# One projection for q, k and v, two more rows in a ring of convolution inputs, and one mask product for two blocks

## The chip, the cores and the metric

The program runs on all 8 cores of one Trainium2 chip: two cores for each of the four images, each with half of the 128 channels of the convolution's output and of everything behind it. No core waits for another. Each core has five engines with instruction streams of their own that meet only at semaphores: TensorE (PE; its weight loads are listed as PEld), VectorE (DVE), ScalarE (ACT), GpSimd (POOL), and SyncE (SP), which issues the transfers. PE writes its products to PSUM, 8 banks of 128 partitions by 512 words; ACT and DVE read them there. The metric is device microseconds of the slowest core; the times shown are three runs and their median.

## The reference, cut to what matters

The first layer is where the change lies. One image is 64 by 64 pixels of 128 channels.

```python
c1 = conv_same(elu(x), W1, b1)                  # 3x3, 128 -> 128
c2 = conv_same(c1, W2, b2)                      # 3x3, 128 -> 256
a, b = split(c2, 2, axis=-1)
c3 = a * sigmoid(b)
f = c3.reshape(B, N, C)                         # N = 4096 tokens, C = 128
q = f @ Wq + bq;  k = f @ Wk + bk               # 4 columns each
v = f @ Wv + bv                                 # 16 columns
dot = einsum('bnd,bmd->bnm', q, k) / 4
dot = dot - (1 - mask) * 1e10                   # mask: strictly lower triangle
dot = dot - max(dot, axis=-1)
e = exp(dot) * mask
atten = einsum('bnm,bmd->bnd', e / (sum(e) + 1e-10), v)
x = x + c3 + tile(atten, 8) @ W3 + b3
```

A second layer follows: a layer norm, linear attention, another norm, a choice of 8 tokens for each of 64 experts and two expert products with about 17 MB of weights. The change doesn't touch it.

## The kernel before, in words

The 4096 tokens are worked in 8 groups of 512 (8 rows of pixels). For each group the first convolution (`c1`) and the two halves of the second (`c2b`, `c2a`) are made on PE by a Winograd-like form over the width: pairs of pixels, four forms (`FORMS`), each number as a high and a low part in the fast 32-bit format (F32R), so three products per form and row offset, each of 128 by 256. The forms of `c1` stand in a ring `cp` of 32 rows, four groups. A `c2` product of one row offset reads 8 neighbouring rows of the ring; where these run over its end, `rows` in `c2` splits the product into one of 7 rows (224 columns) and one of 1 row (32 columns) with the same weights (L705).

Attention for a group `g` then goes so. `qkv` projects with two full-precision products of 128 by 512, one for q (L763) and one for k (L765); each has its values in four copies of 32 rows, and k's spare rows carry v. ACT reads each bank twice: a value (`qv`, `kv`) and the value rounded to F32R (`qh`, `kh`) (L1119 to L1130). `stack` on DVE makes, from value and rounded value, rows that are high parts in some copies and low parts in others (`qst` L1351, `kst` L1354), so that one F32R product of q's and k's rows gives the full sum of four partial products. `v_turn` transposes `kv` on PE in four 128x128 pieces (L853), and DVE copies v out.

The scores are made twice. `max` products (L779, 512 columns a piece) are reduced on DVE to row maxima (L1374). `negmax` gathers them, puts them into spare columns of `dg`, `fold` turns `dg` on PE, DVE adds the result to `qv` (L1395), ACT rounds that (`foldhigh`, L1138), DVE makes `qm` of it (L1405). The `exp` products use `qm` (L801), so the maximum is already subtracted; blocks on the diagonal get a mask by a further product with the identity as one operand (L804). ACT takes the exponential from the bank into `ex` (L1148), and `values` multiplies it with v in batches of four blocks (L828). Three blocks of a group share the diagonal's banks: one has its bank alone, two (384 and 128 columns) share one, the last has 256 columns.

The order is written out by a planner (`plan`): each attention step of `attention_steps` has a weight in `SLACK`, and the convolution's steps of three products each are dealt out between them so that each group's gate is done before its `qkv`. Every engine walks the same list and takes the steps that concern it, strictly in order; SP does so for the loads. Five PSUM banks serve the attention as a ring: each use gets the bank that has been longest free by a count of uses, `HOLD` adding to that count, and PE waits for the last reader of the bank's former use. Two more banks serve the convolution, and one the attention's sums.

At the start POOL clears a few border columns, then makes the forms of the second convolution's weights (`w2_forms`, L415 to L419) when these have landed. The step `ready` prepares small constants on DVE (L1285 to L1287) before the first `qkv`.

Of the kernel before, what the change touches and what calls it, by code (L numbers as in the profile page):

```python
# [26 lines left out]
F32 = mybir.dt.float32  # L27
# [33 lines left out]
VROW = DK + 1  # L61
# [27 lines left out]
COPY_AT = 1  # L89

PLACES = {"qkv": 0.125, "stack": 0.2, "v": 0.425, "stats": 0.6, "ct": 0.725, "z": 0.75,
# [8 lines left out]
HOLD = {"q": 2, "k": 2, "v": 0, "fold": 1, "mh0": 1, "mh1": 1, "ct": 0, "gram": 3, "zt": 0}  # L100

SLACK = {"negmax": 0.805, "fold": 0.637, "foldhigh": 0.541, "copy": 0.952, "foldq": 0.595, "mix": 0.397,
# [3 lines left out]
K_ID, K_NQ, K_NK, K_DEN, K_POW, K_END = 0, 128, 129, 130, 131, 135  # L106
# [30 lines left out]
def attention_steps():  # L137
# [4 lines left out]
    out += [("negmax", 0), ("fold", 0), ("foldhigh", 0)]  # L142
# [7 lines left out]
    for g in range(GROUPS):  # L150
        if g:
            beside[g][COPY_AT + 1].append(("mix", g - 1))
        later = {"qkv": g + 2, "stack": g + 2, "v": g + 2, "ct": g}
        for name, part in PLACES.items():
            if 0 <= later.get(name, g - 1) < GROUPS:
                place(g, part, (name, later.get(name, g - 1)))

    for g in range(1, GROUPS):
# [7 lines left out]
        for n, name in enumerate(("negmax", "fold", "foldhigh", "foldq")):  # L166
# [97 lines left out]
def program(nc, x_cm, x_nat, w1, w2, wqkv, columns, w3, b3, gate_wt,  # L264
# [4 lines left out]
    uses = {"qkv": ("q", "k"), "v": ("v",), "fold": ("fold",), "mix": ("mh0", "mh1"), "ct": ("ct",),  # L269
# [24 lines left out]
    with ctx:  # L294
# [11 lines left out]
        wa = sb("wa", [128, CONV_SLOTS, EQ, HID], c=ring)  # L306
        ring.close()
# [6 lines left out]
        cp = sb("cp", [128, 2, RING, FORMS, PAIRS_W], F32R, c=convctx)  # L314
# [25 lines left out]
        identr = sb("identr", [128, 128], F32R)  # L340
        maskr = sb("maskr", [128, 2, 128], F32R)
        wqs = sb("wqs", [128, 2, 128])
        w3s = sb("w3s", [128, C + 1])
        b3s = sb("b3s", [128, C])
        qv = sb("qv", [128, 2, GT])
        qh = sb("qh", [128, GT], F32R)
        kv = sb("kv", [128, GT])
        kh = sb("kh", [128, GT], F32R)
# [6 lines left out]
        fh = sb("fh", [128, GT], F32R)  # L355
        mpart = sb("mpart", [128, 2, NT, GROUPS])
        nm = sb("nm", [128, NT])
        dg = sb("dg", [128, NT, 128])
# [14 lines left out]
        hs = sb("hs", [128, HID], c=tail)  # L373
# [15 lines left out]
        w1f = qv[:, :, :].rearrange("p a n -> p (a n)")[:, 0:TAPS * 2 * C].rearrange("p (y f c) -> p y f c", y=TAPS, f=2)  # L389
        w2f = ex[:, :, :].rearrange("p a n -> p (a n)")[:, 0:TAPS * 4 * C].rearrange("p (y f c) -> p y f c", y=TAPS, f=2)  # L390
# [10 lines left out]
        def x_forms(g):  # L401

            return cp[:, :, RING - GR - 2:RING] if g == 1 else xp
# [33 lines left out]
        s_zero, s_set, s_setp, s_seta = (semaphore(n) for n in ("zeroed", "setup_dve", "setup_pool", "setup_act"))  # L437

# [19 lines left out]
        q_val, q_high, q_st = (signal(n) for n in ("q_value", "q_high", "q_stacked"))  # L458
        k_val, k_high, k_st = (signal(n) for n in ("k_value", "k_high", "k_stacked"))
# [4 lines left out]
        fold_sum, fold_high, qm_out = (signal(n) for n in ("fold_sum", "fold_high", "q_with_max"))  # L464
# [18 lines left out]
        readers = {"q": q_high, "k": k_high, "v": v_out, "fold": fold_sum, "mh0": t_half, "mh1": t_out,  # L483
# [96 lines left out]
        def _(sp):  # L580
# [4 lines left out]
            def load_small():  # L585
# [6 lines left out]
                sp.dma_start(wqs[:, :, :], wqkv).then_inc(s_b, 16)  # L592
# [81 lines left out]
        def _(pe):  # L674
# [7 lines left out]
            def ready():  # L682

                pe.wait_ge(s_set, 1)
                pe.wait_ge(s_seta, 1)

# [1174 lines left out]
```

## Time and profile before

| | |
|---|---|
| Three runs | 402.19, 404.23 and 404.60 us; median 404.23 us |
| The profiled execution | 404.09 us |
| Its slowest core (5): span from first to last instruction | 402.1 us; the other cores 397.1 to 401.1 us |
| Busy in that span | PE 350.7, PEld 257.1, DVE 271.2, ACT 177.9, POOL 129.5 us |
| Mean granted TensorE clock of core 5 | 0.968 |

Between the span and the execution's time lie 2.0 us. All rows are of core 5. Times in a timeline are microseconds from the span's start; a row may merge several instructions of one kind, and then its length runs from the first start to the last end. PE's products are pipelined: what one costs PE is best read from the distance between starts, not from its own length. A full-precision product is listed as two instructions.

### The profile page before, as it was taken

To read this page: it belongs to the slowest core of one execution; us is meant where nothing else is said; L and a number is where in the kernel's file an instruction comes from. 1 tells how busy PE (TensorE), PEld (TensorE's weight loads), DVE (VectorE), ACT (ScalarE), POOL (GpSimd) and SP (SyncE) were. 2 spreads that over 40 slices of the span, in tenths; PEclk is the share of its full clock that TensorE was granted. 3 is DMA by queue.
4 is the path that set the end of the run, shared out by engine and by line. 5 is a ranking of instruction groups with operands and counts; after the bars stand their busy time and mean duration, and the time that the engine had idled before them with its cause. 6 is when DMAs were issued, how large, how long until landed. Compare 5 with 4: busy or idle time off the path is not lost. (4 is left out here: it accounts for less than half of the span.)

```text
span 402.1 us, 6550 instructions; the slowest of 8 cores (397.1 to 402.1 us)
## 1 busy us (share of the span) xinstructions
PE 350.7 (87%) x2436; PEld 257.1 (64%) x2436; DVE 271.2 (67%) x612; ACT 177.9 (44%) x302; POOL 129.5 (32%) x146
## 2 busy tenths in 40 slices
PE   4656698899999999899999988989988886698995
PEld 2556588788988887686776754655633685376222
DVE  4999955584956967857958867979831248673023
ACT  3443426354425344445446536645678326722001
POOL 0464486777863353240230130110210017500000
PEclk9769899999999999999999999999999999889998
DMA  7510011100000000000000006906900069629902
GB/s 188 182 35 2 33 34 32 51 2 2 0 2 2 27 2 26 2 0 29 1 2 26 2 0 205 332 14 203 342 7 0 2 194 317 257 99 306 328 2 104
DMA packets 8031, 34.09 MB, mean 85 GB/s; under 512 B 1344, under 2 KB 1984, under 8 KB 4800
## 3 DMA queue, kind: packets, MB, share of 16 engines
q1 hardware_dynamic: 8000, 33.68, 25.7%
q8 instruction: 19, 0.31, 0.3%
q14 instruction: 12, 0.10, 0.1%
HBM read 32.62 MB, written 1.05 MB: 84 GB/s over the span
## 5 line engine op out<-in xcount | busy, mean ns | idle before, releaser
L1148 ACT ACTIVATE ex<-ps 128x512 f32<-128x512 f32 (+1 forms) x136 | 75.0, 587 | 63.3 <-PE ps L801 47.5
L705 PE MATMUL ps<-cp,w2s 128*128 128x256 f32 (+2 forms) x624 | 94.3, 288 | 6.0 <-issue 3.9
L1374 DVE TENSOR_REDUCE mpart<-ps 128x1 f32<-128x512 f32 (+2 forms) x144 | 86.1, 636 | 17.3 <-PE ps L779 16.8
L705 PEld LDWEIGHTS ps<-cp,w2s 128*128 128x128 f32 x624 | 85.2, 193 | 12.8 <-issue 7.5
L779 PE MATMUL ps<-kst,qst 128*128 128x512 f32 (+2 forms) x144 | 56.4, 407 | 0.4 <-ACT ex L1148 0.3
L801 PE MATMUL ps<-qm,kst 128*128 128x512 f32 (+2 forms) x144 | 53.3, 399 | 3.7 <-DVE qm L1405 2.9
L705 PE MATMUL ps<-xp,w1s 128*128 128x256 f32 (+1 forms) x252 | 39.3, 308 | 8.3 <-DVE xp L1310 6.7
L705 PEld LDWEIGHTS ps<-xp,w1s 128*128 128x128 f32 x252 | 35.3, 204 | 13.4 <-issue 7.5
L828 PE MATMUL ps<-ex,vs 128*17 128x512 f32 (+2 forms) x288 | 38.4, 562 | 3.5 <-ACT ex L1148 3.5
L801 PEld LDWEIGHTS ps<-qm,kst 128*128 128x128 f32 x144 | 26.4, 188 | 17.4 <-ACT ex L1148 8.5
L779 PEld LDWEIGHTS ps<-kst,qst 128*128 128x128 f32 x144 | 26.7, 188 | 16.1 <-ACT ex L1148 6.4
L1712 POOL TENSOR_TENSOR p<-p 128x256 f32<-128x256 f32 x24 | 21.2, 884 | 36.9 <-ACT p L1100 36.9
L1737 POOL TENSOR_SCALAR rs<-mv 128x4 f32<-128x4 f32 x8 | 1.8, 227 | 95.2 <-issue 85.3
L1100 ACT ACTIVATE p<-ps 128x512 f32<-128x512 f32 x24 | 14.3, 596 | 32.9 <-PE ps L705 28.7
L1724 POOL TENSOR_TENSOR c<-p 128x512 f32<-128x512 f32 x8 | 12.2, 1524 | 26.8 <-DVE p L1332 26.8
L1713 POOL TENSOR_TENSOR p<-p 128x256 f32<-128x256 f32 x24 | 19.3, 805 | 0.0
L1332 DVE SCALAR_TENSOR_TENSOR p<-ps,cols,p 128x512 f32<-128x512 f32 x16 | 11.9, 747 | 9.7 <-POOL p L1713 7.4
L408 POOL TENSOR_TENSOR z2t<-T 128x512 f32<-128x512 f32 x7 | 8.1, 1157 | 27.9 <-DVE T L1327 19.9
L828 PEld LDWEIGHTS ps<-ex,vs 128*17 128x17 f32 x288 | 5.0, 95 | 12.9 <-ACT ex L1148 7.6
L1310 DVE TENSOR_TENSOR xp<-zt,xp 128x1280 fp32r<-128x1280 f32 (+1 forms) x7 | 11.0, 1574 | 3.1 <-ACT xp L1091 3.1
L1413 DVE TENSOR_TENSOR xn<-ps,xn 128x512 f32<-128x512 f32 x8 | 5.5, 684 | 11.3 <-PE ps L853 11.3
L1178 ACT ACTIVATE z<-T,rs 128x128 f32<-128x128 f32 x25 | 10.5, 484 | 5.9 <-DVE rs L1534 5.9
(200 smaller groups left out, 596.6 us busy)
## 6 DMA issues: line engine op xcount, KB each, us to landing
wa<-in_f SPq DMA_DIRECT2D x11, 1024.0 KB, 14.0
late<-in_f SPq DMA_DIRECT2D x6, 1024.0 KB, 15.1
xn<-in_x_nat SPq DMA_DIRECT2D x8, 256.0 KB, 3.3
zt<-in_f SPq DMA_DIRECT2D x2, 1024.0 KB, 6.9
T<-in_f SPq DMA_DIRECT2D x2, 1024.0 KB, 6.5
z<-in_f SPq DMA_DIRECT2D x2, 1024.0 KB, 9.6
xi<-in_x_cm SPq DMA_DIRECT2D x6, 320.0 KB, 3.2
T<-in_w SPq DMA_DIRECT2D x1, 1152.0 KB, 10.1
```

The costliest lines, as they stand in the source:

```text
L705: mm = pe.matmul(acc[:, a, dst, :], w[:, wi, dy, form, lo:lo + C], x[:, xi_, src, form, :], start=(m == wi == xi_ == 0), stop=(m >= HALF - ...
L779: mm = pe.matmul(bank[:, 0:w], qst[:, g % 2, 128 * r:128 * r + 128], kst[:, GT * c:GT * c + w], start=True, stop=(c < g))
L801: mm = pe.matmul(bank[:, at:at + w], kst[:, 128 * i:128 * i + 128], qm[:, g % 2, q0:GT], start=True, stop=not diag)
L828: mm = pe.matmul(pvbank[QUAD * q:QUAD * q + VW, q0:GT], vs[:, i, :], e[:, at:at + w], start=(i < 4 and not (g == 0 and i > 0)), stop=(i >= ...
L1100: act.activation(mc, conv_bank((k, g, "sum")), ACT.Copy).then_inc(m_copied.sem, 1)
L1148: act.activation(ex[:, n % ESL, 0:w], ring(("exp", g, u))[:, 0:w], ACT.Exp).then_inc(e_out.sem, 1)
L1310: dve.tensor_tensor(x_forms(g)[:, 1, rows, :, :], vx[:, rows, :, :], x_forms(g)[:, 0, rows, :, :].bitcast(F32), ALU.subtract).then_inc(x_l ...
L1332: ins = dve.scalar_tensor_tensor(out=(sg if k == "c2b" else ya).rearrange("p (n a) -> p a n", a=2), in0=own, scalar=cols[:, col:col + 1], ...
L1374: dve.tensor_reduce(mpart[:, g % 2, r, c:c + 1], ring(st)[:, 0:w], AX.X, ALU.max).then_inc(smax.sem, 1)
L1712: pool_e.tensor_tensor(ms[:, 0:GT // 2], mc[:, 0:GT // 2], mc[:, GT // 2:], ALU.add)
L1713: pool_e.tensor_tensor(ms[:, GT // 2:], mc[:, 0:GT // 2], mc[:, GT // 2:], ALU.subtract).then_inc(m_added.sem, 1)
L1724: pool_e.tensor_tensor(c3[:, GT * g:GT * g + GT], ya, sg, ALU.mult).then_inc(c3_out.sem, 1)
```

## The change

- `qkv` makes one product (128 by 512) in place of two. Its bank holds four copies of q's 4 rows in partitions 0 to 31, four copies of k's with two rows of ones from partition 64, and two copies of v's 16 rows from partition 96. ACT reads the bank once (`qkh`): each row rounded and scaled by 0 or 1, so that only the rows that are to carry a low part have something to subtract. DVE's `stack` subtracts `qkh` from the bank plus bias: 32 partitions into `qst`, 64 partitions into `kst`.
- v is made by four F32R products of `kst` (stationary, 128 columns) with a selection matrix `vsel` of 16 columns, in place of four transposes; they wait for `kst`.
- `negmax` makes the maximum and its rounded form and puts high and low parts into two columns of `dg`; `fold`'s addition, `foldhigh` on ACT and the former `foldq` become one addition on DVE from the bank and `qst` into `qm` (32 partitions), one unit earlier in the list.
- `cp` has 34 rows: the first and the last row of the ring are kept twice, so a `c2` product never runs over the end. The row's copy is made by one more ACT and one more DVE instruction of 128 columns in two groups (`TWIN`).
- Two diagonal blocks that share a bank get their mask by one product.
- POOL clears `qst`, `qm` and `kst` at its start (6144 columns of 128 partitions); PE and DVE wait for that in `ready`, where DVE makes three small constants in place of one; ACT makes `vsel` in the setup.
- `stack` comes one unit after `qkv`, `HOLD` of the new bank is 4. A scratch tile of the weights and `hs` of the tail lie elsewhere.

The core of the diff:

```diff
-HOLD = {"q": 2, "k": 2, "v": 0, "fold": 1, ...}
+HOLD = {"qk": 4, "v": 0, "fold": 1, ...}
-        for n, name in enumerate(("negmax", "fold", "foldhigh", "foldq")):
+        for n, name in enumerate(("negmax", "fold", "foldq")):
...
+        TWIN = {RING // GR - 1: (GR - 1, 0), RING // GR: (0, RING + 1)}
...
                 def rows(dy):
                     r0, r1 = edges(g, dy)
-                    at = GR * g + dy - 1
-                    wrap = [r for r in range(r0 + 1, r1) if (at + r) % RING == 0]
-                    ends = [r0, *wrap, r1]
-                    return [(slice((at + a) % RING, (at + a) % RING + b - a), slice(a, b))
-                            for a, b in zip(ends, ends[1:])]
+                    at = ring_row(GR * g) + dy - 1
+                    return [(slice(at + r0, at + r1), slice(r0, r1))]
...
-                bank = ring_bank(("q", g))
-                pe.matmul(bank, wqs[:, 0, :], x, start=True, stop=True).then_inc(mmm.sem, 1)
-                bank = ring_bank(("k", g))
-                pe.matmul(bank, wqs[:, 1, :], x, start=True, stop=True).then_inc(mmm.sem, 1)
+                bank = ring_bank(("qk", g))
+                pe.matmul(bank, wqs[:, :], x, start=True, stop=True).then_inc(mmm.sem, 1)

             def v_turn(g):
-                pe.wait_ge(k_val.sem, k_val.at(g))
-                turn(("v", g), kv)
+                pe.wait_ge(k_st.sem, k_st.at(g))
+                bank = ring_bank(("v", g))
+                for t in range(NT):
+                    at = GT * g + 128 * t
+                    mm = pe.matmul(bank[:, DV * t:DV * t + DV], kst[:, at:at + 128], vsel[:, :], start=True, stop=True)
+                mm.then_inc(mmm.sem, 1)
...
-                                   start=True, stop=not diag)
-                    if diag:
-                        mm = pe.matmul(bank[:, at:at + 128], identr[:, :], maskr[:, 1, :], start=False, stop=True)
+                                   start=(at == 0), stop=not diag, skip_group_check=diag)
                     at += w
+                if diag:
+                    n = len(score_units(g)[u])
+                    blocks = bank[:, :].rearrange("p (t c) -> p t c", c=128)[:, 0:3 * n - 2:3, :]
+                    mm = pe.matmul(blocks, identr[:, :], maskr[:, 1:2, :].broadcast_to([128, n, 128]), start=False,
+                                   stop=True, skip_group_check=True)
...
+                act.activation(qkh[:, :], ring(("qk", g)), ACT.Identity, scale=con[:, K_LOW:K_LOW + 1],
+                               bias=hb[:, 0:1]).then_inc(qk_high.sem, 1)
...
+                dve.scalar_tensor_tensor(out=qst[0:QUAD, g % 2, :], in0=bank[0:QUAD, :], scalar=hb[0:QUAD, 1:2],
+                                         in1=qkh[0:QUAD, :].bitcast(F32), op0=ALU.add,
+                                         op1=ALU.subtract).then_inc(q_st.sem, 1)
+                dve.scalar_tensor_tensor(out=kst[0:128 - KROW, GT * g:GT * g + GT], in0=bank[KROW:128, :],
+                                         scalar=hb[KROW:128, 1:2], in1=qkh[KROW:128, :].bitcast(F32), op0=ALU.add,
+                                         op1=ALU.subtract).then_inc(k_st.sem, 1)
...
+                dve.tensor_tensor(qm[0:QUAD, g % 2, :], ring(("fold", g))[0:QUAD, :], qst[0:QUAD, g % 2, :].bitcast(F32),
+                                  ALU.add).then_inc(qm_out.sem, 1)
...
+            for rows in (qst[:, :, :], qm[:, :, :], kst[:, :]):
+                ins = pool_e.memset(rows.bitcast(F32), 0.0)
+            ins.then_inc(s_rows, 1)
```

How the instructions move. First PE, in the second group's stretch of `exp` products, at the step that makes v of the fourth group (`cp,w2s` are products of the second convolution, `kst,qst` a `max` product). Before:

```order
L705 MATMUL ps<-cp,w2s 128x256 x3
L853 MATMUL ps<-con,kv 128x128 x4
L779 MATMUL ps<-kst,qst 128x512
L705 MATMUL ps<-cp,w2s 128x32
L705 MATMUL ps<-cp,w2s 128x224
```

The pair of the last two rows comes three times for a step of the convolution. With the change:

```order
L718 MATMUL ps<-cp,w2s 128x256 x3
L781 MATMUL ps<-vsel,kst 128x16 x4
L791 MATMUL ps<-kst,qst 128x512
L718 MATMUL ps<-cp,w2s 128x256 x3
L791 MATMUL ps<-kst,qst 128x512
```

Four transposes of 128 columns became four products of 16, and the six split products of a step became three whole ones.

Second DVE, from the last maxima of the seventh group to its `qm`. Before:

```order
L1374 TENSOR_REDUCE mpart<-ps 128x1 x2
L1383 TENSOR_REDUCE nm<-mpart 128x4
L1389 COPY dg<-nm 128x4x2
L1374 TENSOR_REDUCE mpart<-ps 128x1 x2
L1478 TENSOR_TENSOR G<-ps,G 128x128
L1395 TENSOR_TENSOR qv<-ps,qv 128x512
L1374 TENSOR_REDUCE mpart<-ps 128x1 x2
L1405 SCALAR_TENSOR_TENSOR qm<-fh,con,qv 128x512
```

With the change:

```order
L1381 TENSOR_REDUCE mpart<-ps 128x1 x2
L1390 TENSOR_REDUCE nm<-mpart 128x4
L1391 TENSOR_REDUCE nmh<-mpart 128x4
L1400 COPY dg<-nmh 128x4
L1401 TENSOR_TENSOR dg<-nm,nmh 128x4
L1381 TENSOR_REDUCE mpart<-ps 128x1 x2
L1481 TENSOR_TENSOR G<-ps,G 128x128
L1381 TENSOR_REDUCE mpart<-ps 128x1
L1408 TENSOR_TENSOR qm<-ps,qst 32x512
```

`qm` comes after three maxima instead of four, with no addition and no step of ACT between, and two small instructions stand ahead of `fold`.

Third ACT, at the projection of the fourth group of tokens (`ex` are exponentials, `asb` the copy of finished sums). Before:

```order
L1148 ACTIVATE ex<-ps 128x512
L1119 ACTIVATE qv<-ps,hb 128x512
L1124 ACTIVATE qh<-ps,hb 128x512
L1129 ACTIVATE kv<-ps,cols 128x512
L1130 ACTIVATE kh<-ps,cols 128x512
```

With the change, for the next group:

```order
L1116 ACTIVATE p<-ps 128x512
L1148 ACTIVATE ex<-ps 128x512 x2
L1137 ACTIVATE qkh<-ps,hb,con 128x512
L1158 ACTIVATE asb<-ps 128x512
L1148 ACTIVATE ex<-ps 128x512
```

One instruction stands where four stood.

## Rows read from the trace of the kernel before

**Rows 1.** Busy time of each engine by stretch; after a colon length, then busy (instructions), clock, DMA.

```profile
core 5: us, PE busy (x) PEld busy (x) DVE busy (x) ACT busy (x) POOL busy (x), PEclk, DMA share, GB/s
0.00:48.00 48.00, 27.95 (x130) 23.45 (x131) 42.20 (x52) 18.27 (x23) 19.63 (x25) 0.83 0.32 92
...
48.00:250.00 202.00, 190.96 (x1336) 155.68 (x1339) 146.02 (x299) 92.60 (x154) 89.04 (x91) 1.00 0.07 20
...
300.00:322.00 22.00, 19.16 (x132) 10.65 (x133) 4.66 (x19) 12.88 (x25) 0.82 (x1) 1.00 0.00 1
322.00:402.00 80.00, 66.02 (x571) 40.44 (x569) 37.46 (x138) 24.41 (x46) 14.51 (x22) 0.94 0.60 202
```

**Rows 2.** PE's waits: for whom, us in total, times, longest.

```profile
PE ps L801 <- DVE qm L1405: 2.9, 3, 1.1
PE ps L763 <- DVE hb L1287: 0.7, 1, 0.7
```

**Rows 3.** Timeline of PE at a projection; columns are start, length, engine, line, operation, count.

```profile
148.77 1.02 PE L763 MATMUL ps<-c,wqs 128*128 128x512 f32 x2
149.63 1.02 PE L765 MATMUL ps<-c,wqs 128*128 128x512 f32 x2
```

**Rows 4.** Timeline of PE, 129 to 133 us: v's transposes, split and whole steps.

```profile
129.77 0.60 PE L853 MATMUL ps<-con,kv 128*128 128x128 f32 x4
130.12 0.48 PE L779 MATMUL ps<-kst,qst 128*128 128x512 f32 x1
130.44 0.83 PE L705 MATMUL ps<-cp,w2s 128*128 128x32 f32 x6
131.10 0.40 PE L779 MATMUL ps<-kst,qst 128*128 128x512 f32 x1
...
132.24 0.52 PE L705 MATMUL ps<-cp,w2s 128*128 128x256 f32 x3
132.60 0.22 PE L779 MATMUL ps<-kst,qst 128*128 128x128 f32 x1
```

**Rows 5.** Timeline of PE at the bank of two diagonal blocks.

```profile
136.66 0.28 PE L801 MATMUL ps<-qm,kst 128*128 128x128 f32 x1
136.77 0.28 PE L804 MATMUL ps<-maskr,identr 128*128 128x128 f32 x1
136.97 1.05 PE L828 MATMUL ps<-ex,vs 128*17 128x512 f32 x8
```

**Rows 6.** Groups by line and shape, DVE and ACT: busy us, mean ns | idle before.

```profile
L1332 DVE SCALAR_TENSOR_TENSOR p<-ps,cols,p 128x512 f32<-128x512 f32 x16 | 11.9, 747 | 9.7 <-POOL p L1713 7.4 <-PE ps L705 1.3 <-issue 0.9
L1354 DVE SCALAR_TENSOR_TENSOR kst<-kh,con,kv 128x512 fp32r<-128x512 f32 x8 | 6.5, 806 | 0.8 <-ACT kh L1130 0.8
L1351 DVE SCALAR_TENSOR_TENSOR qst<-qh,con,qv 128x512 fp32r<-128x512 f32 x8 | 6.3, 787 | 5.6 <-ACT qh L1124 5.6
L1405 DVE SCALAR_TENSOR_TENSOR qm<-fh,con,qv 128x512 fp32r<-128x512 f32 x8 | 6.0, 747 | 2.0 <-ACT fh L1138 1.9
L1395 DVE TENSOR_TENSOR qv<-ps,qv 128x512 f32<-128x512 f32 x8 | 5.5, 688 | 4.5 <-PE ps L853 4.5
L1138 ACT ACTIVATE fh<-qv 128x512 fp32r<-128x512 f32 x8 | 5.0, 628 | 6.0 <-DVE qv L1395 6.0
L1389 DVE COPY dg<-nm 128x8 f32<-128x8 f32 x8 | 2.3, 293 | 0.3
L1478 DVE TENSOR_TENSOR G<-ps,G 128x128 f32<-128x128 f32 x7 | 2.0, 291 | 4.9 <-PE ps L861 4.7
L1056 ACT ACTIVATE identr<-con 128x128 fp32r<-128x128 f32 x1 | 0.3, 293 | 0.0
```

**Rows 7.** Timeline of ACT at the last projection.

```profile
243.31 0.69 ACT L1119 ACTIVATE qv<-ps,hb 128x512 f32<-128x512 f32 x1 [3.08 <-PE ps L763]
245.60 1.59 ACT L1148 ACTIVATE ex<-ps 128x512 f32<-128x512 f32 x3
```

**Rows 8.** Timeline of the start: DVE's clearing, its first step for x, POOL, ACT.

```profile
1.01 0.91 DVE L1235 MEMSET zt<- 128x1024 f32 x1 [1.01 <-PEq L1846]
8.99 0.49 DVE L1296 TENSOR_SCALAR T<-T 128x576 f32<-128x576 f32 x1 [1.98 <-ACT T L1081]
15.30 1.83 POOL L415 TENSOR_TENSOR ex<-T 128x768 f32<-128x768 f32 x1 [14.27 <-DMA zr<-in_masks]
...
24.36 1.47 ACT L1063 ACTIVATE w2s<-ex 128x1536 fp32r<-128x1536 f32 x1
```

More of the change, by code:

```diff
@@ L89 @@
 COPY_AT = 1
-PLACES = {"qkv": 0.125, "stack": 0.2, "v": 0.425, "stats": 0.6, "ct": 0.725, "z": 0.75,
+STACK_LATER = 1
+V_PLACE = 0.425
+PLACES = {"qkv": 0.125, "stats": 0.6, "ct": 0.725, "z": 0.75,
           "gram": 0.875}
@@ L141, in attention_steps @@
     out += [("max", 0, r, 0) for r in range(NT)]
-    out += [("negmax", 0), ("fold", 0), ("foldhigh", 0)]
+    out += [("negmax", 0), ("fold", 0)]
     out += [("foldq", 0)]
@@ L154, in attention_steps @@
         for name, part in PLACES.items():
-            if 0 <= later.get(name, g - 1) < GROUPS:
+            if name != "v" and 0 <= later.get(name, g - 1) < GROUPS:
                 place(g, part, (name, later.get(name, g - 1)))
+        if g + 2 < GROUPS:
+            at = min(int(len(beside[g]) * PLACES["qkv"]) + STACK_LATER, len(beside[g]) - 1)
+            beside[g][at].append(("stack", g + 2))
+            beside[g][max(at, int(len(beside[g]) * V_PLACE))].append(("v", g + 2))
     for g in range(1, GROUPS):
@@ L306, in program @@
         wa = sb("wa", [128, CONV_SLOTS, EQ, HID], c=ring)
+        hs = sb("hs", [128, HID], c=ring)
         ring.close()
@@ L1104, in high_c @@
                 act.wait_ge(c_forms_out.sem, c_forms_out.at(g))
-                at = GR * g % RING
+                if g in TWIN:
+                    row, twin = TWIN[g]
+                    act.activation(cp[:, 0, twin, :, :], vc[:, row, :, :], ACT.Copy)
+                at = ring_row(GR * g)
                 act.activation(cp[:, 0, at:at + GR, :, :], vc, ACT.Copy).then_inc(c_high.sem, 1)
@@ L1166, in _ @@
                       "exp_x": exp_x, "high_x": high_x, "copy_m": copy_m, "high_c": high_c, "tanh": tanh, "qkv": qkv,
-                      "foldhigh": foldhigh, "exp": exponentials,
+                      "exp": exponentials,
                       "copy": copy, "gram": turned}
@@ L1792 @@
     con[DV::QUAD, K_DEN] = 1.0
-    con[:, K_NQ] = np.where(i // QUAD % SPLIT == 1, -1.0, 0.0)
-    con[:, K_NK] = np.where(i // QUAD // SPLIT == 1, -1.0, 0.0)
+    for k in range(SPLIT * SPLIT):
+        con[DK * k:DK * k + DK, K_LOW] = k % SPLIT
+        con[KROW + DK * k:KROW + DK * k + DK, K_LOW] = k // SPLIT
+    con[:, K_SCALE] = np.where(i < QUAD, 0.25, 1.0)
+    for k in range(SPLIT):
+        con[VROW + DV * k:VROW + DV * k + DV, K_LOW] = k
+        rows = VROW - KROW + DV * k
+        con[rows:rows + DV, K_SEL:K_SEL + DV] = np.eye(DV)
     con[:, K_POW:K_POW + NT] = -0.5
```

133 lines of the change are left out of this document (59 added, 74 removed).

## The prediction

> **What bounds the kernel now.** I read the busy times by stretch first, then PE's waits, then PE's timeline inside the widest stretch, and last the groups of DVE and ACT and the start. By stretch [rows 1], the core has one engine that sets the pace for half its time: from 48 to 250 us PE is busy 190.96 of 202.00 us, 94.5%, at clock 1.00, while DVE has 146.02 and ACT 92.60. What is taken from PE there comes off the end, nearly one for one, as long as no other engine is pushed into its place. From 300 to 322 PE has 19.16 of 22. Before 48 DVE is the busy one (42.20 of 48.00); behind 322 stands the second layer, which the change leaves alone and which I take to move as one piece. PE's waits [rows 2] name what the change touches: 2.9 us in three waits for `qm`, and 0.7 us once for `ready`'s `hb`.
>
> **The second projection goes.** q's product starts at 148.77 and k's at 149.63 [rows 3]: one full-precision product of 512 columns costs PE 0.86 us. Eight go: 6.9 us.
>
> **The split products go.** Three products of 256 columns take 0.36 us (132.24 to 132.60); the three pairs of 32 and 224 columns take 0.66 (130.44 to 131.10) [rows 4]. Splitting costs 0.30 us a step, or 0.10 a product. By the formula in `rows`, in two of the eight groups one row offset runs over the end of the ring; it has four forms in each of the two halves of `c2`, so 2 x 4 x 2 = 16 steps of three pairs: 16 x 0.30 = 4.8 us.
>
> **One mask product goes** for each group, at the bank of two diagonal blocks: from 136.66 to 136.77 a product of 128 columns costs 0.11 us [rows 5], and 8 x 0.11 = 0.9 us. Together 12.6 us of PE's work, all but a few tenths of it before 250. Since PE is not busy for the whole of that stretch, I take nine tenths, 11.3 us; the ends are half of it (6.3) and all of it (12.6).
>
> **v.** Four transposes cost 0.35 us (129.77 to 130.12 [rows 4]). Four products of 16 columns are not in this trace. The nearest rows are the split products: the six pieces of 32 and 224 columns come 0.11 us apart on average, so narrow pieces there did not come cheap. Four by 0.11 is 0.44, against 0.35. I take no change; the ends are +0.7 us in all (8 x 0.09) and -2.8 us (the products cost nothing, 8 x 0.35). The Trainium skill (TensorE: Matmul & The Clock Gate, section Back-to-back issue gap) states about 60 cycles, or 25 ns, between products of 1 to 64 columns; an estimate by that page is 0.1 us for the four, which would make the sum smaller by some 2 us. The split pieces at 0.11 us do not show that.
>
> **The chain to `qm`.** Before, three products of DVE and ACT stood in a row behind `fold`: the addition at 688 ns, ACT's rounding at 628, and `qm` at 747 [rows 6]. Now one addition stands there. It reads PSUM as the addition did and has 512 columns, so I price it at 688 ns; no row here has that shape on 32 partitions, so I give nothing for the fewer partitions. The chain loses 628 + 747 = 1.4 us and gets two small instructions ahead of `fold`, at about the 0.29 of the copy into `dg` less what that copy itself shrinks by: 0.2 to 0.3. It ends some 1.2 us sooner in its own time, and the list has it one unit and one maximum earlier on DVE. The longest wait for `qm` was 1.1 us [rows 2], so two of the three should go entirely: -2.4 of 2.9 us. The bounds are -1.2 (DVE is late for other reasons) and -2.9.
>
> **DVE and ACT.** In `stack`, 787 + 806 ns become two instructions of one PSUM and one SBUF input, for which the nearest row is the 747 of L1332 [rows 6]: -0.1 us a group. With the addition gone and the small instructions added, DVE loses about 0.6 us a group. `stack` now waits for one step of ACT, not two; it stands one unit behind `qkv`, and what is queued behind it on DVE are the row maxima, which free the banks that PE writes next. Before, the waits ahead of `stack` and `kst` came to 5.6 and 0.8 us over eight groups [rows 6], so I expect no more after. ACT's four activations of a projection end 2.29 us after the first began (243.31 to 245.60 [rows 7]), with an `exp` queued behind them; one of 0.69 takes their place, 1.6 us less, and 0.63 less for `foldhigh`. ACT is not the bound before 250 (92.60 of 202), so this is worth something only where PE waits for the exponentials that free banks, behind the last projection: I take -1.0 us, with 0 and -2.0 as ends. The new bank is released by `kst` at once, without the reads of two banks, so I put no wait there.
>
> **What is added.** `ready` has two more small steps on DVE: taken at 0.15 each (half of the 291 to 293 ns of the small groups [rows 6], since they have a few columns only), 0.3 us, where PE already waited 0.7 [rows 2]. The twin rows are two instructions of 128 columns on ACT and two on DVE: 293 ns as L1056 on ACT and 291 as L1478 on DVE [rows 6], 1.2 us if all of it lay in PE's way; taken at 0.4, because only ACT's rounding and DVE's subtraction of the group's forms are delayed, and PE's next use of them is a step's distance off. `vsel`'s copy is one more small ACT step before 24.36. Together +0.7.
>
> **POOL's clearing.** POOL has nothing to do from its first small clears until 15.30, where the masks' transfer releases it [rows 8]. 6144 columns at DVE's rate for clearing, 0.91 us for 1024, take 5.5 us, begun about 1 us, ended by 6.5; at POOL's own rate with two inputs, 1.83 us for 768 columns, 14.6 us, ended at 15.6. The first hides it entirely, the second moves POOL by 0.3 us, and ACT takes the three forms only at 24.36. Priced at 0 on this count; POOL's idle time is the cover.
>
> **The sum.** -11.3 (PE) - 2.4 (`qm`) - 1.0 (ACT) + 0.7 (added) = -14.0 us. The profiled execution took 404.09 us, span 402.1 and 2.0 around it; that gives a span of 388.1 and **390 us**. The median of the three runs is 404.23, so the profiled execution stands for them.
>
> **The rivals.**
>
> *Half of PE's time is not realised.* The freed time is given back at DVE and POOL, which have the convolution's elementwise chain between the steps: DVE waited 7.4 us for POOL's `p` at L1332 [rows 6]. PE would then arrive earlier at the same wait. -6.3 - 1.2 + 0.7 = -6.8, or 397 us. Against it: DVE at 146.02 and POOL at 89.04 of 202 [rows 1] have slack, and the work of both falls or stays.
>
> *Narrow products cost next to nothing.* Then v gives back up to 2.8 us more, and the time is 387. For it: a 16-column moving operand has half of the narrowest piece in the trace. Against it: pieces with 32 columns did not come under 0.11 on average with their 224-column neighbours, and each needs its own stationary load of 128 columns. It is the page's rule above that would bring it about.
>
> *The clearing holds DVE up.* If POOL's clearing runs at the slow rate, to 15.6, and DVE's in-place step at 8.99 [rows 8] can't run beside it, DVE begins the first pixels 6.6 us later, in the stretch that DVE bounds: 397 us. The page SBUF — State Buffer of the Trainium skill, section Who interferes with whom, states that a two-port form of DVE and a GpSimd instruction block each other for a whole instruction. For it is only that DVE is the busy engine before 48 [rows 1]; in this trace no wide POOL instruction runs at that time, so nothing shows it. Against it: the fast rate has it over by 6.5.
>
> *Slower: the clock falls.* Every stretch of attention before had clock 1.00, even 300 to 322 with PE busy 87% of it [rows 1]; before 48, with PE at 27.95 of 48, it was 0.83, and behind 322, at 66.02 of 80, 0.94. If PE, with less to do, waits longer for the other engines and the clock goes to the lower of its two levels for a part of 250 to 322, PE's work there takes twice as long. In 300 to 322 alone that is 19.16 us more, 409 us. It decides from the point where over 14 us of PE's work are at the lower level. Against it: the waits I remove are PE's own, and the change leaves nothing for it to wait longer for.
>
> That the change doesn't do what it says can be left out: in the order of PE the transposes, split products and second projection are gone.
>
> **How the numbers follow.** Forecast 0.72, half of PE's time 0.14, narrow products nearly free 0.05, clearing 0.05, clock 0.04. The low end has all of PE's 12.6, all of `qm` 2.9, ACT's 2.0 and v's 2.8: -20.3, or 384. The high end is that of the two rivals at 397. A measurement of this kernel can tell some 1% from no change, 4 us: 400 to 408. Faster than that are the forecast and the first three rivals, less a little for mishaps that I don't see: 0.92. Slower is the clock, 0.04, and 0.04 is left for the same.
>
> **What would show it.** The projection as one pair of rows, 0.86 us to the next start; 16 steps of `c2` at 0.36 instead of 0.66; one mask product at the shared bank; PE's busy time in the attention down by about 12 us and its idle time about the same; the waits for `qm` near 0.5 us; ACT with one row a projection. If PE's idle time rises by what its work falls, the first rival holds. If DVE's first row after 8.99 comes late, the third. A v step well under 0.35 us shows the second. A clock under 1.00 between 48 and 322 shows the last. I am wrong in size if the split products cost less than 0.30 in other places, or if the new `qm` has a new wait behind the maxima ahead of it.

## The result, and the profile after

| | before | with the change |
|---|---|---|
| Runs beside each other | 14, median 403.87 us | 14, median 400.31 us (398.42 to 401.96) |
| Ratio of the runs, 95% interval | | 0.9924 [0.9907, 0.9942] |
| Profiled execution, span of the slowest core | 404.09 us, 402.1 (core 5) | 400.35 us, 398.4 (core 7) |
| Mean span of the eight cores | 399.1 us | 395.6 us |

The change makes the kernel 0.8% faster, some 3.5 us where 14 were forecast. 400.31 lies outside the range of 384 to 397.

The first view is the one of [rows 1], busy time by stretch, of the changed kernel's slowest core: length, then busy (instructions) of PE, PEld, DVE, ACT, POOL, the granted clock, the DMA's share.

```profile
0.00:48.00 48.00, 28.38 (x129) 24.15 (x130) 42.06 (x52) 18.39 (x24) 24.88 (x28) 0.79 0.34 91
48.00:250.00 202.00, 186.77 (x1280) 153.96 (x1280) 148.47 (x312) 77.69 (x127) 85.42 (x91) 0.97 0.07 22
300.00:322.00 22.00, 19.25 (x138) 12.75 (x139) 6.14 (x26) 9.95 (x19) 1.25 (x2) 1.00 0.05 10
```

In 48 to 250, where the clock had been 1.00, it is 0.97, and PE has lost only 4 us of busy time, in part since what runs at the lower clock counts for longer. What PE waits for between 84 and 192 us stands in the waits: whom for, us in total, times, longest. First the kernel before, its core 5:

```profile
PE ps L861 <- DVE zr L1450: 1.1, 1, 1.1
PE ps L705 <- DVE p L1332: 0.7, 1, 0.7
PE ps L853 <- DVE dg L1389: 0.7, 1, 0.7
PE ps L801 <- DVE mpart L1374: 0.4, 1, 0.4
PE ps L853 <- DVE mpart L1374: 0.3, 1, 0.3
```

Then the changed kernel, its core 7:

```profile
PE ps L813 <- DVE kst L1362: 2.6, 1, 2.6
PE ps L868 <- DVE dg L1401: 2.5, 1, 2.5
PE ps L781 <- DVE kst L1362: 1.5, 1, 1.5
PE ps L876 <- DVE zr L1453: 0.8, 1, 0.8
PE ps L791 <- DVE kst L1362: 0.6, 1, 0.6
```

3.2 us of waits have become 8.0, and three of them are new and long: an `exp` product for `kst` (L813), the first `fold` for `dg` (L868), and `v` for `kst` (L781). All three are waits for DVE.

The first of them in order of time is the `fold`. DVE's timeline around it, with start, length, line, tile and count:

```profile
87.47 0.68 DVE L1381 TENSOR_REDUCE mpart<-ps 128x1 f32<-128x512 f32 x1
88.17 0.75 DVE L1336 SCALAR_TENSOR_TENSOR p<-ps,cols,p 128x512 f32<-128x512 f32 x1
88.83 0.69 DVE L1346 TENSOR_TENSOR cp<-z2t,cp 128x128 fp32r<-128x128 f32 x1
89.45 1.75 DVE L1349 TENSOR_TENSOR cp<-z2t,cp 128x1024 fp32r<-128x1024 f32 x1
91.13 0.94 DVE L1490 TENSOR_SCALAR p<-p 128x512 f32<-128x512 f32 x1
91.99 0.15 DVE L1390 TENSOR_REDUCE nm<-mpart 128x4 f32<-128x4 f32 x1
...
92.58 0.15 DVE L1401 TENSOR_TENSOR dg<-nm,nmh 128x4 f32<-128x4 f32 x1
```

The last maximum (L1381) is done at 88.15; `negmax` (L1390 to L1401) could have followed. The planner, which has one attention step less there (`foldhigh`), deals out the convolution's steps otherwise, and puts the twin row, the subtraction of the forms and the tanh step (L1346, L1349, L1490) ahead of it. PE, whose products before it end near 90.3, stands until 92.79:

```profile
92.79 1.12 PE L868 MATMUL ps<-con,dg 128*128 128x128 f32 x4 [2.46 <-DVE dg L1401]
```

And behind the waits the clock goes. Busy times by stretches of 4 us, same columns as above:

```profile
88.00:92.00 4.00, 2.33 (x19) 2.05 (x17) 3.98 (x6) 1.12 (x2) 4.00 (x5) 1.00 0.00 0
92.00:96.00 4.00, 3.21 (x16) 3.21 (x17) 0.78 (x6) 0.00 (x0) 1.33 (x2) 0.57 0.00 0
...
180.00:184.00 4.00, 2.46 (x19) 2.05 (x17) 2.91 (x10) 0.60 (x1) 0.00 (x0) 1.00 0.04 6
184.00:188.00 4.00, 2.99 (x10) 2.61 (x11) 3.56 (x7) 1.72 (x3) 0.00 (x0) 0.57 0.20 61
```

With PE busy 2.33 of 4 us, the next 4 us are granted 0.57: some 3.4 us at 0.5, the lower of the two levels (1.2 for 2.4 GHz), which takes 1.7 us of PE's work. The same again at 184.

The long wait at 182 to 185 us has DVE's list behind it too:

```profile
180.95 0.16 DVE L1427 TENSOR_SCALAR rd<-ps 128x2 f32<-128x2 f32 x1 [1.94 <-PE ps L857]
...
182.78 0.74 DVE L1336 SCALAR_TENSOR_TENSOR p<-ps,cols,p 128x512 f32<-128x512 f32 x1
183.44 0.73 DVE L1359 SCALAR_TENSOR_TENSOR qst<-ps,hb,qkh 32x512 fp32r<-32x512 f32 x1
184.20 0.76 DVE L1362 SCALAR_TENSOR_TENSOR kst<-ps,hb,qkh 64x512 fp32r<-64x512 f32 x1
184.99 1.29 DVE L1381 TENSOR_REDUCE mpart<-ps 128x1 f32<-128x512 f32 x2
```

The sixth group's `stack` (L1359, L1362) stands behind `mix` (from L1427), for which DVE first waits 1.94 us, and ahead of maxima that PE's next banks hang on. Before, it stood behind two of those maxima.

For a sum I take the stretches between PE's first projection, its eight projections, and its last `exp` product, as the mean over the eight cores of a profile, and with them what the clock took (the sum over windows of 1 us of one minus the granted clock):

| us, mean of 8 cores | before | changed | four moves (f_four, below) |
|---|---|---|---|
| first `c2` product to first projection | 14.0 | 15.0 | 14.9 |
| first projection to last `exp` product | 256.4 | 251.3 | 243.5 |
| of it lost to the clock | 0.0 | 4.4 | 1.0 |
| last `exp` product to the end | 84.5 | 84.6 | 84.1 |

From the first projection to the last `exp` product the change won 5.1 us, and without what the clock took 9.5. PE's idle time in that stretch (all waits, mean of the cores) is 15.4 us before, 19.1 with the change and 14.5 with four moves.

While l_wrap, m_proj, n_hold and k_ready ran, half of the cores had a lower clock behind 320 us, those of the kernel before beside them too (median 410.0 us), so of these four only stretches up to the last `exp` product are used.

### The profile page after: what moved, and what is told of

The parts are those of the page before. It is cut to its first block and busy times, and to the rows that moved or that the text cites. A ratio compares the mean times of both kernels' runs of the same rounds, so it can differ in the third digit from the quotient of the medians.

```text
span 398.4 us, 6378 instructions; the slowest of 8 cores (393.0 to 398.4 us)
## 1 busy us (share of the span) xinstructions
PE 344.1 (86%) x2364; PEld 254.1 (64%) x2364; DVE 270.5 (68%) x624; ACT 161.2 (40%) x273; POOL 131.1 (33%) x149
## 3 DMA queue, kind: packets, MB, share of 16 engines
HBM read 32.57 MB, written 1.05 MB: 84 GB/s over the span
## 5 line engine op out<-in xcount | busy, mean ns | idle before, releaser
L1381 DVE TENSOR_REDUCE mpart<-ps 128x1 f32<-128x512 f32 (+2 forms) x144 | 86.2, 637 | 24.8 <-PE ps L791 23.8
L718 PE MATMUL ps<-cp,w2s 128*128 128x256 f32 (+1 forms) x576 | 93.7, 301 | 3.8 <-issue 2.5
L718 PEld LDWEIGHTS ps<-cp,w2s 128*128 128x128 f32 x576 | 83.9, 202 | 11.0 <-issue 6.3
L813 PE MATMUL ps<-qm,kst 128*128 128x512 f32 (+2 forms) x144 | 52.9, 400 | 4.8 <-DVE kst L1362 2.6
L718 PE MATMUL ps<-xp,w1s 128*128 128x256 f32 (+1 forms) x252 | 40.9, 315 | 7.7 <-DVE xp L1314 7.0
L718 PEld LDWEIGHTS ps<-xp,w1s 128*128 128x128 f32 x252 | 37.0, 213 | 12.7 <-issue 7.6
L813 PEld LDWEIGHTS ps<-qm,kst 128*128 128x128 f32 x144 | 26.2, 190 | 19.3 <-ACT ex L1148 8.5
L1116 ACT ACTIVATE p<-ps 128x512 f32<-128x512 f32 x24 | 14.3, 595 | 42.8 <-PE ps L718 42.8
L1336 DVE SCALAR_TENSOR_TENSOR p<-ps,cols,p 128x512 f32<-128x512 f32 x16 | 12.0, 748 | 11.5 <-PE ps L718 4.2
L1730 POOL TENSOR_TENSOR c<-p 128x512 f32<-128x512 f32 x8 | 10.5, 1307 | 26.2 <-DVE p L1336 26.2
```

Of the source, the lines that this page charges most:

```text
L718: mm = pe.matmul(acc[:, a, dst, :], w[:, wi, dy, form, lo:lo + C], x[:, xi_, src, form, :], start=(m == wi == xi_ == 0), stop=(m >= HALF - ...
L813: mm = pe.matmul(bank[:, at:at + w], kst[:, 128 * i:128 * i + 128], qm[:, g % 2, q0:GT], start=(at == 0), stop=not diag, skip_group_check= ...
L1116: act.activation(mc, conv_bank((k, g, "sum")), ACT.Copy).then_inc(m_copied.sem, 1)
L1336: ins = dve.scalar_tensor_tensor(out=(sg if k == "c2b" else ya).rearrange("p (n a) -> p a n", a=2), in0=own, scalar=cols[:, col:col + 1], ...
L1381: dve.tensor_reduce(mpart[:, g % 2, r, c:c + 1], ring(st)[:, 0:w], AX.X, ALU.max).then_inc(smax.sem, 1)
```

## Three waits, taken away one by one

**Theory 1:** the work taken from PE was worth what the forecast said, and went into three new waits for DVE and into falls of the clock behind them. **Theory 2:** PE's work had been cover for the chain of the convolution on DVE and POOL, and a wait that is taken away comes back at the next product. **Theory 3:** the clock falls there whatever PE waited for.

Each kernel moves steps in the planner's list and nothing else; PE's own list stays word for word the same, only DVE's differs. The edit, with one entry for each step that is moved and the step behind which it goes:

```diff
+MOVES = [(("negmax", 0), ("max", 0, 3, 0))]
...
-    assert n == len(conv)
+    for step, behind in MOVES: out.remove(step) or out.insert(out.index(behind) + 1, step)
```

**a_negmax** has this one. 

> The changed kernel with one thing moved: DVE does the first group's four small steps of negmax straight behind the last of its maxima, ahead of the forms' subtraction (0.7 and 1.8 us) and the tanh step (0.9 us); PE's list is the same. Theory 1 (the expected gain went into three new waits of PE for DVE and into falls of the clock behind them): PE's wait of 2.5 us at fold (L868 for dg) goes, and so does the fall of the clock that follows at 91 to 95 us (1.7 us): 3 to 4 us less, about 396.5 where the changed kernel has 400.3, ratio to the kernel before 0.981 to 0.985. Theory 2 (PE's removed work was only cover for the convolution's chain on DVE and POOL; a wait taken away comes back at the next convolution product): under 1 us, ratio 0.990 to 0.994, and PE waits for p or cp some 2 us more. Theory 3 (the clock falls where it does whatever PE waited): 2.5 us less, ratio 0.986, the fall near 92 us stays.

Measured 0.9834 [0.9803, 0.9864]: 0.9% under the changed kernel. The wait for `dg` near 90 us is gone from the waits; of it 1.1 us have come back as a wait for `p`, and no core has a fall of the clock between 88 and 100 us, where all eight had one. This is theory 1, with a small part of theory 2.

**b_stack2** has `(("stack", 2), ("max", 1, 1, 0))`. 

> The changed kernel with one thing moved: DVE stacks the fourth... third group's q and k (group 2) two maxima earlier, ahead of two additions, two maxima and the forms of x (together 3.4 us); PE's list is the same. Theory 1: PE's wait of 1.5 us for kst at the products that make v (L781) goes, and with it the fall at 106 to 112 us on those cores that show one there (1.7 us): 1.5 to 3.2 us less, about 397.5, ratio 0.984 to 0.988. Theory 2: under 0.7 us, ratio 0.990 to 0.994, the additions and forms of x that are now later hold PE up instead. Theory 3: 1.5 us less, the fall stays.

Measured 0.9932 [0.9906, 0.9957]: nothing gained. The wait at `v` went, but PE now waits longer at the second `fold`. PE's waits from 100 to 125 us on core 1, first in the changed kernel, then here:

```profile
PE ps L868 <- DVE dg L1401: 2.0, 1, 2.0
PE ps L781 <- DVE kst L1362: 1.5, 1, 1.5
```

```profile
PE ps L868 <- DVE dg L1401: 3.7, 1, 3.7
```

3.5 us became 3.7 in one piece. Core 1 has the longest second wait of the changed kernel; on the other seven it is 0 to 0.9 us, and here it is 3.7 on all eight. So the time came back, and somewhat more of it, as in theory 2: an order that served one of DVE's customers sooner served the next one later. The rows of core 1 show two of the 3.7 us: DVE waits 0.99 us for POOL's `p` ahead of L1336, and the copy of four columns into `dg` takes 1.14 us, where it takes 0.17 in the changed kernel. It ends with a step of POOL:

```profile
115.00 1.14 DVE L1400 COPY dg<-nmh 128x4 f32<-128x4 f32 x1
114.86 1.25 POOL L1735 TENSOR_TENSOR xn<-xn,b3s 128x512 f32<-128x512 f32 x1
```

The copy takes 1.14 us on all eight cores here and 1.14 to 1.15 in d_three. So what the move ran into is in part a meeting of DVE with POOL.

**c_stack5** has `(("stack", 5), ("max", 4, 1, 1))`. 

> The changed kernel with one thing moved: DVE stacks the sixth group's q and k (group 5) ahead of the mixing steps and the addition (2.5 us of work, and the wait for PE ahead of it), so that the bank of the projection is free earlier; PE's list is the same. Theory 1: the wait of 2.6 us of the exp product for kst (L813), whose bank it is, goes, and with it the fall of the clock at 183 to 187 us (1.7 us): 3 to 4.3 us less, about 396.5, ratio 0.980 to 0.985. Theory 2: under 1 us, ratio 0.990 to 0.994. Theory 3: 2.6 us less, ratio 0.986, the fall stays.

Measured 0.9819 [0.9793, 0.9844]: 1.05% under the changed kernel. The wait for `kst` at 182 us is gone, and so are the falls at 177 to 191 us, which seven of eight cores had. Theory 1.

**d_three** has all three. 

> The changed kernel with all three steps of DVE moved. Theory 1: the sum, 6.6 us of waits and 3.4 to 5.1 us of clock, 9 to 11 us less than the changed kernel: 389.5 to 391.5, ratio 0.964 to 0.970; the clock stays at 1.00 from 52 to 322 us on all cores, and what the forecast gave for the work of PE (11.3 us) is there. Theory 2: 397 to 400, ratio 0.984 to 0.992, with PE's waits for the convolution's p, cp and xp up by 4 us or more. Theory 3: 6.6 us less, 393.7, ratio 0.975, with clock falls on every core between 88 and 190 us.

Measured 0.9783 [0.9745, 0.9821], about 395, not 390: all eight cores still have a fall between 110 and 119 us, behind the 3.7 us wait that the second move makes.

## The waits' cost shown from the other side

**e_two** has the two moves that helped. 

> The changed kernel with two steps of DVE moved: the first group's negmax ahead of the forms' subtraction and the tanh step, and the sixth group's stack ahead of the mixing steps; PE's list is the same. Theory 1 (each wait counts with its own length and with the fall of the clock behind it): the gains of the two single moves (0.9 and 1.05%) add up: ratio to the kernel before 0.970 to 0.976, about 393 where the kernel before has 404; no fall of the clock near 92 and 184 us on any core. Theory 2 (the time comes back elsewhere): no better than the better of the two alone, 0.981 to 0.984.

Measured 0.9801 [0.9731, 0.9870], an interval too wide to tell. The stretch to the last `exp` product does: 246.5 us, for 251.3. The single moves had 248.9 and 248.7 there, so their gains of 2.4 and 2.6 us add up to 4.8, as theory 1 has it. No fall of the clock is left near 92 or 184 us; six of eight cores have one between 103 and 118, four of them behind the wait at `v`, cores 4 and 7 behind one of 2.0 us at the second `fold`.

**f_four** has those two and two more: `(("v", 2), ("max", 1, 3, 1))`, which moves PE's four products, and `(("low_c", 5), ("negmax", 1))`, which takes 1.7 us of DVE's work out of the way of the second `fold`. 

> The kernel with two moves, and two more: the products that make v of the third group stand four maxima later on PE, and DVE's subtraction of the sixth group's forms (1.7 us) comes behind the second group's negmax. Moving the stack earlier brought nothing, because DVE itself is behind from 100 to 116 us and the wait came back at the second fold. Theory 1, with that said: taking DVE's work away from in front of the second fold, and not only re-ordering it, removes PE's waits of 1.5 us (v) and 0.5 to 1.9 us (fold) and the fall of the clock that follows them between 106 and 119 us (1.7 us, up to 3.4): 2 to 4.5 us less than with two moves, ratio 0.962 to 0.968. Theory 2: DVE and POOL pace this stretch whatever the order; PE then waits for p at a product of the convolution: ratio as with two moves, 0.970 to 0.976.

Measured 0.9667 [0.9609, 0.9724], some 390 us: faster than the kernel before, and 2.6% under the changed kernel's ratio. The waits from 84 to 192 us, core 0:

```profile
PE ps L718 <- DVE p L1336: 1.1, 1, 1.1
PE ps L868 <- DVE dg L1401: 1.0, 1, 1.0
PE ps L813 <- DVE mpart L1381: 0.9, 1, 0.9
PE ps L876 <- DVE zr L1453: 0.8, 1, 0.8
PE ps L791 <- DVE kst L1362: 0.6, 1, 0.6
```

4.4 us for 8.0, none longer than 1.1, and from 67 to 322 us no core's clock is under 1.00. So 100 to 116 us was not paced by DVE as such: what it had to do ahead of the second `fold` was too much. Which of the two new moves brought how much is not shown, as they were not run apart.

**g_late_before** is the other way round: the kernel before, with `(("negmax", 0), ("tanh", 2))`. 

> The kernel before, with one thing moved: the first group's negmax on DVE comes behind the forms' subtraction (1.2 us) and the tanh step (0.95 us), as in the changed kernel; nothing else differs, and PE's list is the same. Theory 1: PE gets a wait of about 2 us at the first fold (L853 for dg, near 90 us) that was not there, and a fall of the clock right behind it (1.7 us) on every core: 3.5 to 4 us slower, ratio 1.008 to 1.011. Theory 3 (the wait costs its own length, and the clock falls for other reasons): 2 us, ratio 1.004 to 1.006, clock at 1.00 from 52 to 322 us. Theory 2: PE would have waited for the convolution's p behind it in any case: ratio 0.998 to 1.003.

Measured 1.0091 [1.0057, 1.0125]. PE gets the wait, and the clock falls behind it; on core 4, PE's timeline and the stretches by 4 us:

```profile
92.69 0.73 PE L853 MATMUL ps<-con,dg 128*128 128x128 f32 x4 [2.39 <-DVE dg L1389]
```

```profile
90.00:94.00 4.00, 1.61 (x11) 1.40 (x10) 3.15 (x5) 0.78 (x2) 3.98 (x5) 0.89 0.00 0
94.00:98.00 4.00, 4.00 (x26) 4.00 (x25) 1.43 (x3) 0.63 (x1) 0.39 (x1) 0.68 0.00 0
```

Seven of eight cores show the fall between 91 and 100 us. In the kernel before none did; nothing else of it was changed. From the first projection to the last `exp` product it takes 260.0 us for 256.4, 1.9 of them lost to the clock. Theory 3 is out: it is the wait that brings the fall. Not every wait does: core 6 had the wait here and kept its clock.

## What the removed work was worth

**h_wrap** puts the split products back, on the kernel with two moves; `rows` splits again at the ring's end. 

> The kernel with two moves, where the products of the second convolution are split at the ring's end again (48 pairs of 32 and 224 columns for 48 whole ones, as before the change); the ring keeps its 34 rows and their copies. If PE's work counts one to one where no wait hides it (the forecast's term): 4.8 us more than the kernel with two moves, ratio to the kernel before 0.982 to 0.987. If DVE paces 100 to 142 us, where the splits are, as the stack's move suggested: under 2 us more, ratio 0.973 to 0.978.

```diff
-                    at = ring_row(GR * g) + dy - 1
-                    return [(slice(at + r0, at + r1), slice(r0, r1))]
+                    at, ends = GR * g + dy - 1, [r0, *(r for r in range(r0 + 1, r1) if (GR * g + dy - 1 + r) % RING == 0), r1]
+                    return [(slice(ring_row(at + a), ring_row(at + a) + b - a), slice(a, b)) for a, b in zip(ends, ends[1:])]
```

Measured 0.9844 [0.9785, 0.9904] beside 0.9801: intervals that overlap. By stretches, 248.3 for 246.5 us; without the clock's share (1.3 lost in two moves' third-to-fourth stretch, 0.6 here) 1.2 more from the third to the fourth projection and 2.2 from the fourth to the fifth.

**l_wrap** does the same on the kernel with four moves. 

> The kernel with four moves, with the products of the second convolution split at the ring's end again (all 48 pairs). The same on the kernel with two moves cost 3.0 us, where the third and fourth groups' stretch had waits of PE that hid some of it. Theory 1 (PE's work counts in full where no wait is left): the projections of the third to fifth groups come 2.4 us farther apart in each of the two stretches, 4.8 us in all, ratio 0.976 to 0.980 (four moves 0.967). Rival (the splits cost less than the 0.30 us a step that the row at 130 us gave, or DVE still paces 94 to 116 us): 3 us, 2.1 of it in the later stretch, ratio 0.973 to 0.975.

Measured, without the clock's share: third to fourth projection 21.0 us for 19.7, fourth to fifth 28.5 for 26.4, 3.4 us in all: the rival's number. A step's three pairs take 0.67 us of starts here too (0.035 from a product of 32 columns to the one of 224 behind it and 0.188 from that to the next of 32, against 0.120 between whole ones), so the price of 0.30 was right, which the rival had doubted. But PE's wait of 1.0 us for the second `fold` stands between those steps, and is gone in l_wrap: of the first 2.4 us, 1.0 was cover.

**m_proj** makes each projection twice. 

> The kernel with four moves, where PE makes each projection twice into the same bank (the second product overwrites the first with the same values), which is the work of the projection that the change removed. Theory 1 (one to one): 8 x 0.86 = 6.9 us more, 0.017 in the ratio, 0.982 to 0.986. Rival (the projections of the first two groups and of the last two stand where PE waits for others, so that only four or five of eight are paid for): 3.4 to 4.3 us, ratio 0.975 to 0.978.

```diff
-                pe.matmul(bank, wqs[:, :], x, start=True, stop=True).then_inc(mmm.sem, 1)
+                [pe.matmul(bank, wqs[:, :], x, start=True, stop=True) for _ in range(2)][1].then_inc(mmm.sem, 1)
```

Measured 250.3 us for 243.5 from the first projection to the last `exp` product: 6.8, where 6.9 was the price. Without the clock's share, each of the seven stretches between projections grew by 0.5 to 1.1 us, and the last by 1.0. One to one.

**n_hold** has f_four's moves but for the sixth group's `stack`, and `HOLD` of `qk` 6 in place of 4. 

> The kernel with four moves, but the sixth group's stack stays where the change put it, behind the mixing steps; in its place the projection's bank counts as held two uses longer (6 in place of 4), so that the exp product gets another bank. If the wait of 2.6 us is one for the bank alone (theory 1): the wait of L813 for kst goes as with the stack's move, and the time is that of four moves, ratio 0.963 to 0.971. If DVE's lateness holds PE up by another way (the maxima queued behind stack): a wait of 1 to 2.6 us at a max or exp product near 180 us stays, ratio 0.972 to 0.978.

The `exp` product of L813 got another bank, and PE waited all the same, on core 2 from 84 to 192 us:

```profile
PE ps L791 <- DVE mpart L1381: 3.1, 1, 3.1
```

The sixth to seventh stretch was 33.8 us for 30.6, a fall of the clock on five of eight cores in it. So the wait was not one for that bank alone, as I had thought. `stack` and the maxima stand in one list behind `mix`, for which DVE waits, and the bank that PE took instead was released late too.

**k_ready** has four moves, and DVE does `ready`'s steps behind the first tanh step. 

> The kernel with four moves, where DVE does the steps of ready behind the first tanh step, in 2.0 us in which it was idle, in place of behind the addition that it was idle for. Theory 1 (the start's loss of 1 us against the kernel before is the small steps of ready, 1.0 us where 0.3 was forecast, in PE's way): PE's wait of 1.6 us for hb goes, the first projection comes about 1.4 us sooner, until it waits for c of POOL: ratio to the kernel before 0.961 to 0.966 where four moves have 0.967. Theory 2 (the addition that now stands behind ready is what PE waits for): same as four moves, 0.966 to 0.969.

```diff
-                      "ready": ready, "forms_c": forms_c, "tanh": gate_scale, ...
+                      "ready": lambda: None, "forms_c": forms_c, "tanh": lambda g: (gate_scale(g), ready() if g == 0 else None), ...
```

The first projection comes 13.8 us behind the first `c2` product, for 14.9; PE's wait for `hb` is gone and one of 0.2 for `c` has taken its place. The falls that three of eight cores had near 60 us in f_four are gone on all of them. Theory 1.

## Why the prediction was wrong

**Step that failed: "I put no wait there", and for `fold` that nothing but two small instructions came ahead of it.** The sum has no term for a new wait of PE. The runs showed three, of 2.5, 1.5 and 2.6 us, and falls of the clock behind them. "I expect no more after" held as it stands: DVE's idle time ahead of `stack` and `kst` was 1.6 and 0.3 us, for 5.6 and 0.8. But that is what DVE waits for, and not what PE waits for. I read in the order of DVE what was queued behind `stack`, and compared what DVE waits for before it. I did not go through the list the other way, from each place where PE waits for DVE back to what stands ahead of that step on DVE. Two of the three waits are seen in the order alone: `negmax` behind L1346, L1349 and L1490, with lengths in the trace of before (the subtraction 1.2 us, the tanh step 0.95), and `stack` ahead of maxima and behind `mix`. The order excerpt that I chose was of the seventh group, where DVE is free. The banks' uses I had counted in PE's products; a bank that DVE frees, and no longer ACT, is counted in DVE's list.

The waits cost 4.4 us (246.9 us without the clock's share, against 242.5 with four moves), and the clock behind them another 4.4.

**The rival of the clock** had a chance of 0.04, with "the change leaves nothing for it to wait longer for" against it. Its mechanism is what happened, in 48 to 250 and not behind 250, in pieces of 1.7 us and not for a whole stretch. I took the rows of 300 to 322, where PE was busy 87% at clock 1.00, for a proof that the clock bears idle time; there it is many short pauses, here one of 2.5 us.

**The rival of half the work** gave 397, nearer to the time, but by luck: it had PE wait more for `p`, and those waits fell from 3.5 to 2.1 us (mean of the cores).

**The other steps, by what they measured:**

| term | forecast | measured |
|---|---|---|
| second projection | -6.9 | -6.8 (m_proj) |
| split products | -4.8 | -3.4 (l_wrap); 0.31 us a step, 1.0 us in the place of a wait |
| one mask product | -0.9 | not taken by itself |
| `v` | 0 | 0.36 for 0.35 us, below |
| waits for `qm` | -2.4 | -2.1: 0.8 us are left of the 2.9 of [rows 2] |
| ACT, behind the last projection | -1.0 | -0.6: PE's waits for `ex` there are 2.6 us for 3.2 |
| `ready` | +0.3 | +1.0 |
| POOL's clearing | 0 | 0: ended at 6.25 us |

The terms in the stretch from the first projection to the last `exp` product come to -14.3 in the forecast (all but `ready`'s 0.3); from 256.4 us to 242.5 with four moves and no clock loss it is -13.9. The sum held there, though the split products and ACT brought less than their terms: I had taken nine tenths of PE's work, and the second projections came off whole. The stretch behind the last projection shrank by 2.1 us (71.3 for 73.4), but 1.0 of that is the eighth second projection (m_proj) and 1.0 the third wait for `qm`, so it isn't ACT's. The time of 390 came with f_four, which took away what the change had put in PE's way.

The rows that answer to [rows 4], [rows 6] and [rows 8]: `v` and a whole step on PE, the one activation on ACT, the longest piece of POOL's clearing.

```profile
130.35 0.51 PE L781 MATMUL ps<-vsel,kst 128*128 128x16 f32 x4
130.71 0.48 PE L791 MATMUL ps<-kst,qst 128*128 128x512 f32 x1
131.03 0.52 PE L718 MATMUL ps<-cp,w2s 128*128 128x256 f32 x3
131.39 0.39 PE L791 MATMUL ps<-kst,qst 128*128 128x512 f32 x1
```

```profile
L1137 ACT ACTIVATE qkh<-ps,hb,con 128x512 fp32r<-128x512 f32 x8 | 6.2, 780 | 12.3 <-PE ps L773 12.3
```

```profile
2.73 3.52 POOL L1694 MEMSET kst<- 128x4096 f32 x1
```

From 130.35 to 130.71 four products of 16 columns take 0.36 us, 0.09 each, between the two bounds. The 0.11 that I took for narrow pieces was an average of two distances, 0.035 us behind a product of 32 columns and 0.188 behind one of 224 (l_wrap). The Trainium skill (TensorE: Matmul & The Clock Gate, section Back-to-back issue gap) gives its 25 ns for a product by itself, without the load of its weights. These four, with weights of their own, do not come that close. 4096 columns are cleared in 3.52 us, 0.88 us for 1024, the faster of the two rates that I gave, so the rival of the clearing had nothing to stand on.

**`ready`** failed in its size. For two steps on one column I took 0.15 us each. On core 7, whose rows these are, they took 0.69 and 0.76 us, on the other seven cores 0.74 and 0.20 to 0.21:

```profile
59.52 0.17 DVE L1287 TENSOR_SCALAR wqs<-wqs 128x32 f32<-128x32 f32 x1
59.60 0.69 DVE L1288 TENSOR_TENSOR hb<-cols,con 128x1 f32<-128x1 f32 x1
60.22 0.76 DVE L1289 SCALAR_TENSOR_TENSOR hb<-cols,con 128x1 f32<-128x1 f32 x1
```

## What to carry to other kernels

Where an engine that is the bound gets less to do, go through its waits in the new order: for each step that it takes from another engine, what stands ahead of that step there, and how long that takes. The wait of 2.6 us near 182 us cost some 4.2 (c_stack5), as the clock fell behind it. And a wait is moved, not removed, when the engine waited for is itself behind: take work out of its way, or put it where it is idle.

## What the runs showed of the hardware

The two steps on `hb` took 0.69 and 0.76 us for one column on core 7. POOL's steps in the same stretch:

```profile
59.55 0.72 POOL L1718 TENSOR_TENSOR p<-p 128x256 f32<-128x256 f32 x1 [0.57 <-ACT p L1116]
60.24 0.72 POOL L1719 TENSOR_TENSOR p<-p 128x256 f32<-128x256 f32 x1
```

DVE's first ends with POOL's first (60.29 and 60.27), its second with POOL's second (60.98 and 60.96). In k_ready, where POOL's step had ended at 54.28, the first of them on core 0 is:

```profile
54.30 0.14 DVE L1288 TENSOR_TENSOR hb<-cols,con 128x1 f32<-128x1 f32 x1
```

That is 0.14 us; over the eight cores it is 0.14 to 0.18. The Trainium skill (SBUF — State Buffer, section Who interferes with whom) states that a DVE instruction with two SBUF inputs contends with a GpSimd instruction that reads SBUF, and these rows agree: each small step lasted until POOL's had ended. It is the other half of the section from which the prediction had drawn a rival for the clearing.

The same kind of step made one of PE's waits longer: on core 1 of the changed kernel the last step of the second `negmax` (L1401, four columns) took 1.24 us where it takes 0.16 on the other seven, beside the POOL step L1735 of b_stack2's rows, and PE's wait at the second `fold` is 2.0 us there and 0.9 at most on the others.
